# Moving Pool's tensor work to VectorE, starting the second layer after two turned quads, and resizing the rings

## The edit

VectorE does x_lo, the residual additions, the sums of the weights and those of the samples; Pool keeps two iota instructions. Four quads, taken by turns from two samples, go through layer 0 before the tiles; the first tile waits for two turned quads, the third for three, and 28 quads are interleaved in group 0. In group 0 ScalarE makes the head of the first half of a quad and VectorE that of the second. The stages of group 0 stand in another order, low-rank tiles follow the last tiles of a column half, and quads up to the middle of group 2 use three banks. The ring of split slots has 7 instead of 8 places, that of raw slots 6 instead of 4. Identity tiles are stored split and loaded from the second half of group 0 on, so that 584 instead of 616 tiles are split and 16 instead of 96 additions of the identity are made on them.

```diff
-W_SLOTS = 8
-RAW_SLOTS = 4
+W_SLOTS = 7
+RAW_SLOTS = 6
 X_SLOTS = 4
 KPAIRS = KH // 2
-AHEAD = 6
-SP_AHEAD = 7
+AHEAD = 5
+LEFT_AHEAD = 6
+SP_AHEAD = 6
...
-    ("A11", "B", B11, SIDE0, True), ("A12", "B", B21, SIDE1, False),
-    ("A11", "B", B12, None, True), ("A12", "B", B22, None, False), "L12", "L11",
+    ("A11", "B", B11, SIDE0, True), ("A11", "B", B12, None, True), ("A12", "B", B21, SIDE1, True),
+    ("A12", "B", B22, None, True), "L12", "L11",
...
+def is_identity_tile(entry):
+    _, _, source, quarter, k, j, *_ = entry
+    return source == "B" and quarter in (B11, B22) and k // (CHUNK // P) == j
...
+KEPT = [n for n, entry in enumerate(TILES) if (is_identity_tile(entry) if entry[8] in (1, 4) else n % 2 == 0)]
...
+def is_split_tile(g, n):
+
+    if g == 0:
+        return n < N_FIRST // 2 or not is_identity_tile(FIRST_TILES[n])
+    return not is_identity_tile(TILES[n]) if g == 1 else n not in KEPT
...
-FIRST_QUAD_STEPS = [4, 10, 15, 20, 25, 31, 37, 42, 48, 53, 59, 65, 71, 76, 82, 87, 93, 99, 107, 112, 117, 122, 127, 133]
-QUAD_STEPS = [9, 15, 25, 31, 41, 47, 57, 63, 69, 75, 81, 87, 93, 99, 111, 117]
-
-LAST_TURNED = 2 * QUADS + 14
...
+START_QUADS = 4
+FIRST_QUAD_STEPS = [-1, 3, 8, 13, 19, 24, 28, 33, 37, 42, 46, 50] + [int(50 + 5.4 * i) for i in range(1, 17)]
+QUAD_STEPS = [9, 15, 25, 31, 41, 47, 57, 63, 69, 76, 82, 88, 93, 99, 112, 118]
+EARLY_STEPS = dict(enumerate(FIRST_QUAD_STEPS + [N_FIRST + n for n in QUAD_STEPS], START_QUADS))
+
+LAST_TURNED = 2 * QUADS + 12
+LAST_SPARE = 2 * QUADS + 14
...
+def pe_turning_step(q):
+
+    n = EARLY_STEPS[q] + 11 + (q >= FIRST_QUADS) + (q >= 2 * QUADS) if q >= START_QUADS else q - 1
+    while True:
+        latest = max(i for i in EARLY_STEPS if EARLY_STEPS[i] <= n)
+        if n >= EARLY_STEPS[latest] + 3:
+            return n
+        n += 1
...
+        def splits_at(g, n):
+
+            if known(g, 0) and n < 2:
+                return [(0, 2 + 2 * n), (0, 3 + 2 * n)]
+            if known(g, 0) and n == 2:
+                return [(0, 6), (0, 7)]
+            to = ahead(g, n + AHEAD)
+            return [to] if to is not None and is_split(*to) else []
...
+        def identities_at(g, n):
+
+            return [to for to in splits_at(g, n + 2) if is_diagonal(*to)] if n + 2 < n_tiles(g) else []
...
+        def halves_at(g, n, offset):
+
+            return ([(group, q, h) for group, q in quads_at(g, n, offset) for h in range(HALVES)
+                     if h == 0 or has_spare(group, q)]
+                    + [(group, q, 1) for group, q in quads_at(g, n, offset + 2) if not has_spare(group, q)])
...
+            if has_spare(g, q):
+                return [*layer0_ps, spare_ps][use]
...
         @block.gpsimd
         def _(pool):
-            def x_rests(g, q):
-                pool.wait_ge(x_hi_ready, quad_no(g, q) + 1)
-                nc.gpsimd.tensor_tensor(x_lo[:, q % 2, :], piece_of(q), x_hi[:, q % 2, :].bitcast(F32), ALU.subtract
-                                        ).then_inc(x_lo_ready, 1)
-
-            def residual(g, q):
-                pool.wait_ge(masked_ready, quad_no(g, q) + 1)
-                nc.gpsimd.tensor_tensor(piece_of(q), piece_of(q), masked[:], ALU.add).then_inc(x1_ready, 1)
-
...
-            def s4(g, pair):
-                pool.wait_ge(s2_ready, KPAIRS * (g - 1) + pair + 1)
-                nc.gpsimd.tensor_tensor(quarter_of("S4", pair), quarter_of("A12", pair), quarter_of("S2", pair),
-                                        ALU.subtract).then_inc(s4_ready, 1)
...
-                for n in range(n_tiles(g)):
-                    for group, q in quads_at(g, n, -2):
-                        x_rests(group, q)
-                    for group, q in quads_at(g, n, 10):
-                        residual(group, q)
-                    if known(g, 0):
-                        for i in range(BUILDS):
-                            if 0 <= n - build_step_of(i) < 4:
-                                make_sums(i, n - build_step_of(i))
-                        continue
-                    for pair in range(KPAIRS):
-                        if n == 17 + 2 * pair:
-                            s3(g, pair)
-                            s1(g, pair)
-                        if n == 24 + 4 * pair:
-                            s2(g, pair)
-                        if n == 25 + 4 * pair:
-                            s4(g, pair)
...
+            def x_rests(g, q):
+                ve.wait_ge(x_hi_ready, quad_no(g, q) + 1)
+                rest(x_lo[:, q % 2, :], piece_of(g, q), x_hi[:, q % 2, :]).then_inc(x_lo_ready, 1)
+
+            def residual(g, q):
+                ve.wait_ge(masked_ready, quad_no(g, q) + 1)
+                nc.vector.tensor_tensor(piece_of(g, q), piece_of(g, q), masked[:], ALU.add).then_inc(x1_ready, 1)
+
...
+            def make_sums(i, step):
+
+                k, j, done = i // 2, i % 2, 3 * i
+                if step == 0:
+                    ve.wait_ge(build_loaded[i % 2], DMA * (i // 2 + 1))
+                    if i < 2 * KH and k // (CHUNK // P) == j:
+                        at = k % (CHUNK // P) * P
+                        for quarter in (B11, B22):
+                            piece = built[:, i % 2, quarter, at:at + P]
+                            nc.vector.tensor_tensor(piece, piece, ident[:], ALU.add).then_inc(build_diag_ready, 1)
+                elif i == 2 * KH:
+                    if step == 1:
+                        nc.vector.tensor_tensor(built[:, i % 2, 0:2], built[:, i % 2, 0:2], built[:, i % 2, 2:4],
+                                                ALU.subtract).then_inc(build_ready, 1)
+                elif step == 1:
+                    if k // (CHUNK // P) == j:
+                        ve.wait_ge(build_diag_ready, 2 * (k + 1))
+                    difference(i, T1, B12, B11).then_inc(build_step, 1)
+                    difference(i, T3, B22, B12).then_inc(build_step, 1)
+                elif step == 2:
+                    ve.wait_ge(build_step, done + 1)
+                    difference(i, T2, B22, T1).then_inc(build_step, 1)
+                else:
+                    ve.wait_ge(build_step, done + 3)
+                    difference(i, T4, B21, T2).then_inc(build_ready, 1)
...
+            def s1(g, pair):
+                if pair == 0:
+                    ve.wait_ge(x1t_ready, quad_no(g, QUADS))
+                nc.vector.tensor_tensor(quarter_of("S1", pair), quarter_of("A21", pair), quarter_of("A22", pair),
+                                        ALU.add).then_inc(s1_ready, 1)
...
                     for group, i, j in evictions_at(g, n, "ve"):
                         evict(group, i, j)
-                    to = ahead(g, n + AHEAD)
-                    after = ahead(g, n + AHEAD + 1)
-                    if after is not None and is_diagonal(*after):
-                        add_identity(*after)
-                    if to is not None and is_split(*to):
+                    for group, q, h in halves_at(g, n, 3):
+                        if known(g, 0) and h == 1:
+                            act_head(group, q, 1)
+                        act_rests(group, q, h)
+                    for group, q in quads_at(g, n, 8):
+                        mask(group, q)
+                    for to in splits_at(g, n):
                         right_rests(*to)
-                    for half, end in enumerate(SIDE_ENDS):
+                    for group, q in quads_at(g, n, -2):
+                        x_rests(group, q)
+                    for to in identities_at(g, n):
+                        add_identity(*to)
+                    for half, end in enumerate(side_ends(g)):
                         if n == end + 3:
                             ve.wait_ge(gate_step, GATE_STEPS * (2 * g + half) + 1)
                     for group, m in slices_at(g, n):
                         left_rests(group, m)
+                    for group, q in quads_at(g, n, 8):
+                        residual(group, q)
+                    if known(g, 0):
+                        for i in range(BUILDS):
+                            if 0 <= n - build_step_of(i) < 4:
+                                make_sums(i, n - build_step_of(i))
+                    else:
+                        for pair in range(KPAIRS):
+                            if n == 14 + 2 * pair:
+                                s3(g, pair)
+                            if n == 22 + 2 * pair:
+                                s1(g, pair)
+                            if n == 24 + 4 * pair:
+                                s2(g, pair)
+                            if n == 25 + 4 * pair:
+                                s4(g, pair)
                     for group, q in quads_at(g, n, -4):
-                        if q % CHUNKS == 0:
+                        if q % CHUNKS == 0 and not (known(group, 0) and q < FIRST_QUADS):
                             session(group, q // CHUNKS)
-                    for h in range(HALVES):
```

(140 more changed lines are left out.)

467 lines of the change are left out of this document (234 added, 233 removed).

## The computation

```python
# x (32, 128, 2048) float32; every sample has its own session and language
xm = x * (channel < channel_counts)                # layer 0
h = gelu(einsum('bct,bch->bht', xm, W_sess[session_ids]) + b_sess[session_ids])
x = x + (einsum('bht,hs->bst', h, W2) + b2) * (t < seq_lens)
base = einsum('btd,od->bto', x, W)                 # layer 1, W is 2048 x 2048
logits = einsum('btd,ed->bte', x, Wr) + 5.0 * one_hot(language_ids)
topw, topi = top_k(logits, 2)
gates = sum(one_hot(topi) * softmax(topw))
lora = einsum('bter,bte,eor->bto', einsum('btd,erd->bter', x, A), gates, B)
out = x + base + 2.0 * lora
```

## Where the time went without the edit

| | |
|---|---|
| time, median of three | 1967.22 us (1964.42 to 1967.32) |
| profiled execution: its time, its span | 1968.79 us, 1967.0 us |
| TensorE matmul busy | 1888.6 us (96%) |
| VectorE busy | 1560.8 us (79%) |
| ScalarE busy | 1038.1 us (53%) |
| Pool (GpSimd) busy | 673.5 us (34%) |
| DMA | 491.21 MB, mean 250 GB/s |

### One profiled run, no edit

One profiled execution on the slowest core, in us unless ns is written; L12 is line 12 of the kernel. 1 busy time (PEld: TensorE's weight loads), 2 busy tenths in 40 slices (PEclk: granted clock), 3 DMA queues, 4 the chain that ended last, 5 costly groups with the idle time before them and its releaser, 6 DMA issues. The chain is left out here.

```text
span 1967.0 us, 26599 instructions
## 1 busy us (share of the span) xinstructions
PE 1888.6 (96%) x8696; PEld 1546.8 (79%) x8696; DVE 1560.8 (79%) x2554; ACT 1038.1 (53%) x1805; POOL 673.5 (34%) x455
## 2 busy tenths in 40 slices
PE   6898899999999999999999999999999999999998
PEld 4776777777878888878888788878888788887887
DVE  7898888768677797888788897888878888888434
ACT  5565556756666455544555445544555445653331
POOL 4565665243221532216222261215322261223100
PEclk9899999999999999999999999999999999999999
DMA  3767777778888877887767867878767867778787
GB/s 128 241 227 247 263 272 255 233 270 260 280 299 301 261 230 229 261 259 244 247 219 246 304 202 234 279 227 266 245 204 261 280 223 250 231 236 280 265 269 260
DMA packets 173787, 491.21 MB, mean 250 GB/s; under 512 B 19794, under 2 KB 24018, under 8 KB 165330
## 3 DMA queue, kind: packets, MB, share of 16 engines
q1 hardware_dynamic: 173650, 489.52, 75.7%
HBM read 407.13 MB, written 82.31 MB: 249 GB/s over the span
## 5 line engine op out<-in xcount | busy, mean ns | idle before, releaser
L901 DVE TENSOR_TENSOR right<-raw,right 128x512 fp32r<-128x512 f32 x616 | 517.5, 846 | 311.3 <-ACT right L801 308.2
L1152 PE MATMUL main_ps<-right,left 128*128 128x512 f32 x1824 | 735.2, 403 | 9.1 <-issue 4.8
L1154 PE MATMUL main_ps<-right,left 128*128 128x512 f32 x1824 | 716.4, 393 | 0.0
L1153 PE MATMUL main_ps<-right,left 128*128 128x512 f32 x1824 | 715.5, 392 | 0.0
L801 ACT CAST right<-raw 128x512 fp32r<-128x512 f32 x616 | 379.3, 620 | 509.7 <-PE main_ps L1154 302.7
L652 POOL TENSOR_TENSOR x_lo<-rows,x_hi 128x512 fp32r<-128x512 f32 x128 | 183.4, 1433 | 727.5 <-ACT x_hi L762 727.4
L1152 PEld LDWEIGHTS main_ps<-right,left 128*128 128x128 f32 x1824 | 345.0, 189 | 78.7 <-issue 15.1
L1154 PEld LDWEIGHTS main_ps<-right,left 128*128 128x128 f32 x1824 | 344.3, 189 | 76.6
L1153 PEld LDWEIGHTS main_ps<-right,left 128*128 128x128 f32 x1824 | 345.9, 190 | 63.4
L657 POOL TENSOR_TENSOR rows<-rows,masked 128x512 f32<-128x512 f32 x128 | 193.6, 1513 | 353.2 <-DVE masked L936 353.2
L966 DVE STREAM_TRANSPOSE x1t<-rows 32x256 f32<-32x256 f32 x656 | 285.8, 436 | 11.8 <-POOL rows L657 1.2
(11 more groups left out here) (96 smaller groups left out, 2170.0 us busy)
## 6 DMA issues: line engine op xcount, KB each, us to landing
right<-right_kept SPq DMA_DIRECT2D x360, 512.0 KB, 5.2
raw<-w SPq DMA_DIRECT2D x320, 256.0 KB, 4.3
raw<-right_sums SPq DMA_DIRECT2D x256, 256.0 KB, 4.5
out<-acc SPq DMA_DIRECT2D x64, 512.0 KB, 8.6
rows<-x SPq DMA_DIRECT2D x31, 1024.0 KB, 7.4
right_kept<-right SPq DMA_DIRECT2D x60, 512.0 KB, 4.5
sums<-w SPq DMA_DIRECT2D x16, 1024.0 KB, 6.1
right_sums<-sums SPq DMA_DIRECT2D x16, 1024.0 KB, 5.8
```

Source lines behind the costliest of these rows:

```text
L901: return nc.vector.tensor_tensor(out_, whole, head.bitcast(F32), ALU.subtract)
L1152: nc.tensor.matmul(out_, left_hi, right_hi, start=start, stop=False, skip_group_check=resumed)
L1153: nc.tensor.matmul(out_, left_hi, right_lo, start=False, stop=False, skip_group_check=resumed)
L1154: return nc.tensor.matmul(out_, left_lo, right_hi, start=False, stop=stop, skip_group_check=resumed)
```

## A guess before measuring

The prediction took TensorE to bound the kernel, with time lost early. It counted 12 us from the start, 14 from idle time between 100 and 500 us and 2 from later groups: 1967 - 28 = 1939 us, range 1912 to 1964.

## Timing with the edit

The edit saved 2.4% of the run time.

The kernel takes 1918.97 us in the median of four runs (1917.15 to 1920.21) against 1967.24 us, a ratio of 0.9757 with a 95% interval of 0.974 to 0.9774: 48 us faster, where 28 us were forecast. The profiled execution took 1917.15 us, its span is 1915.3 us.

The account below looks back on a forecast made before the run.

Parts of the forecast that it names:

- Pool lengthened VectorE's operations, and VectorE's total does not grow: Whole kernel: with Pool silent, splits take 692 ns instead of 846; VectorE's total stays near 1,560 us.
- The strongest way to slower: VectorE's 846 and 1026 ns not from Pool: VectorE limits every group, about 1995 us; chance of slower by over 0.2%: 0.11.
- the idle time between 100 and 500 us: TensorE's idle time in this early stretch: 14 us to be gained.
- the later groups gain 2 us because each hop between engines gets shorter: Later groups: 2 us gained; shorter hops between engines, and Pool's 1.5 us leave the chain.
- the start: Before the tiles: VectorE serves four quads instead of eight, tiles begin some 20 us earlier; 12 us counted.
- The dropped splits and identity additions: VectorE's work: 584 splits instead of 616, 80 identity additions fewer, counted within the 114 and about 115 us given back.

## Review

### Why the prediction was right in its direction, and where it failed

**The main cause.** Most of the 48 us come from the new schedule and the rings, the smaller part from the move of Pool's work. With the work back on Pool and all the rest of the change in place the kernel took 0.982 of the time before, against 0.9757 with it on VectorE, so about 35 of the 48 us stay without the move; with the move alone it took 0.9981, a gain of under 4 us. Of the parts that were undone one at a time, the rings weigh most: with 8 split and 4 raw slots again (and splits six tiles ahead instead of five, loads seven instead of six) the kernel took 0.9882, so the new rings are worth about 25 us (0.0125 x 1967). In groups 0 and 1, where nearly every tile is split from a raw one, ScalarE waited 76 us for raw tiles of the weights and their sums with four slots before the change and 92 us in that run; with six it waits 9 us. The third bank for layer 0, act_lo ahead of the splits on VectorE and the earlier low-rank tiles are worth 37 us when undone together (0.9944), 27 us as the sum of the three undone singly. These values overlap and add up to more than 48. That each part gives slack to the same waits of group 0, which takes up four more quads with TensorE idle for 13.5 us instead of 26.3, is our reading; no run isolates it. The ring run changed four numbers at once; that the raw slots are what counts in it rests on the waits. The early start was not undone by itself, and the new rings were not tried in the kernel before.

**Right: Pool lengthened VectorE's operations, and VectorE's total does not grow.** The forecast was that the splits go from 846 ns to 692 and the total stays near 1,560 us; measured are 687 ns and 1519.1 us. The strongest way to slower, that these lengths have another source than Pool, is ruled out: with Pool doing idle subtractions beside the changed kernel the splits rose to 809 ns and the time, in the one run made, to 2021 us. The trace before shows it split by split: the 412 of 616 during which Pool ran nothing took 687 ns on average, the 88 with Pool busy for more than 90% of their time 1374 ns, so the mean of 846 is a mixture. The Trainium skill, "SBUF — State Buffer", section "Who interferes with whom", says that a VectorE instruction with two inputs in SBUF contends with a GpSimd instruction that reads SBUF, and one with at most one such input does not (outside the two-port modes). The trace agrees, since the additions with one operand in PSUM kept 679 ns before, 680 after and 677 beside the busy Pool.

**Mis-sized: the idle time between 100 and 500 us.** The forecast gave it 14 us. Over these 400 us TensorE's idle time fell from 34 to 11 us, 23 us less. Its wait for act_lo, read as 38.3 us in all, was 47.9 with that before the matmuls into spare_ps. VectorE, for which about 300 us of work were counted in the first group, was busy 261 there. Cut at the same work, and counting TensorE's idle time plus the share of each stretch by which the mean granted clock (its two levels are 1.2 and 2.4 GHz) stood below full, groups 0 and 1 lost 39 us (325.9 - 299.6 + 0.04 x 325.9) and 15 us before, and lose 20 us and nothing after: 34 us. This is an estimate, as the engine can be idle while the clock is low. Two things were left out. The granted clock, which stood at the lower level for parts of the early stretches with waits (mean 0.96 in group 0, 0.98 after), recovers with them; before, it is 13 of the 39 us. And the new rings, the banks and the order were read in the diff but given no term, although ScalarE's waits for raw tiles, 76 us, stood in the trace before.

**Failed: the later groups gain 2 us because each hop between engines gets shorter.** They gain about 3 us, but not so. There the move costs time: 2.1 us per group with the new schedule (225.8 with the work on Pool, 227.9 on VectorE), 4.7 with the old (228.4 to 233.1). Pool's 1.5 us per operation were on no path that TensorE waited for: in two later groups of the kernel before TensorE waited 3.6 us, all of it for acc and act_lo. VectorE, which has its work in a fixed order, was busy 191 of 228 us and got more to do per group (193.6 with the new schedule, 196.7 with the old); with the move alone TensorE's waits for it in two groups rose from 3.6 to 10.6 us. The move pays early, above all in group 0, where Pool was busy 188.55 of 325.9 us and a split took about 1.0 us beside it: 23 us with the new schedule (337.2 to 314.0), some 21 with the old; in group 1 it is 1.4 us with the new and 8 with the old. The new schedule takes the price back in the later groups: about 1.6 us in each by the order on VectorE, 1.4 by the place of the low-rank tiles, 4.2 by these and the bank together.

**Nearly right in size, for half of its reason: the start.** Forecast were tiles 20 us earlier, as VectorE has half as many quads to serve and about half the time for each, and 12 us net. The first tile starts 22.4 us earlier, with 62 matmuls fewer before it (66 instead of 128); by the count above the start lost 31 us before (24.0 idle, 0.11 x 60.3 clock) and loses 23 now, so the net is 8 us. Little of it comes from the move, which leaves mainly the fewer quads: with the work on Pool the first tile starts at 38.1 us as well, with the move alone at 56.0 instead of 60.3.

**The dropped splits and identity additions** had a term of their own in what VectorE gets back. They are worth nothing measurable: without the kept identity tiles the kernel took 0.9744 of the time before, with them 0.9757, within each other's intervals.

**What was luck.** The forecast of 28 us was reasoned from the move and the early start. The move brings about 12 us with the new schedule and under 4 with the old, the start about 8. By these figures the kernel gains as much as was forecast, and more, only with the rings and the order, which had no term.

What stays open: why the later groups are 2.1 us shorter with Pool at work although the splits there take 926 ns (in two groups TensorE waited 0.7 us there and 3.0 without Pool's work, which is about half of the difference), which of the four numbers of the rings counts, and what the early start is worth by itself.

### What to carry to other kernels

Moving work from a slower engine to one that shares it is to be costed stage by stage: the same move gave 23 us in the stage where the slow engine was busy more than half of the time and cost 2 to 5 us in each of the later groups, where it was not on the path. Look at the waits of the engine that feeds the feeder (here ScalarE for raw tiles) before adding up the busy time of the one that was changed: new rings, two more raw slots among them, were worth about 25 us, moving 432 operations about 12. And undo parts together as well as singly, since parts of a schedule that each give slack to the same wait can hide one another: three of them cost 27 us as a sum and 37 us together.

### What the runs showed of the hardware

VectorE's splits of 128x512, with both inputs in SBUF, took 687 ns on average with Pool doing nothing beside them. Where Pool was busy for more than 90% of a split's time they took 1374 ns in the kernel before, 1537 with the work back on Pool, and 988 beside Pool's smaller subtractions of 128x256. So a mean over a stage tells how many of the operations fell beside Pool: 846 ns over the kernel before, 961 with the work back on Pool in the new schedule, and 1202 in its group 0, where Pool was busy 61% of the time; that kernel was still 33 us faster than the one before.

Not only operations with two inputs in SBUF slowed: VectorE's head copy act_hi of 128x512 took 629 ns on average before, 637 with the work back on Pool and 420 with Pool silent, while its transposes of 32x256 took 436 ns in all of them. The Trainium skill, "SBUF — State Buffer", section "Who interferes with whom", lists copies and casts among the instructions that can take the port pair shared with GpSimd. The times of the head copy fit that.
